# Cross attention's values with 32 stationary columns per head, two units alternating, on eight cores

### What is the reference?

```python
def _L1_xattn_ref(q, latent_kv, Wq, Wkv_expand, Wout):
    ...
    qp = q @ Wq.T
    kv = latent_kv @ Wkv_expand.T
    k, v = jnp.split(kv, 2, axis=-1)
    ...  # 16 heads of width 16
    scores = jnp.einsum('bhqd,bhkd->bhqk', qh, kh) * inv_sqrt_d
    scores = jnp.where(causal, scores, jnp.finfo(scores.dtype).min)
    attn = jax.nn.softmax(scores, axis=-1)
    out = jnp.einsum('bhqk,bhkd->bhqd', attn, vh)
    return out.transpose(0, 2, 1, 3).reshape(b, sq, H) @ Wout.T
...
x = x + jnp.tanh(g_xattn[0]) * _L0_xattn_ref(ctx_512, _layernorm(x), ...)
x = x + jnp.tanh(g_ffn[0]) * _L0_ffn_ref(_layernorm(x), ...)      # dense + 8 experts
x = x + jnp.tanh(g_xattn[1]) * _L1_xattn_ref(_layernorm(x), ctx_512, ...)
x = x + jnp.tanh(g_ffn[1]) * _L1_ffn_ref(_layernorm(x), ...)      # self attention + 32 experts
```

### Which lines change?

The stationary tile of a head is its 16 values twice, 32 columns, with no zeros, and the product goes to rows 32j to 32j+32 of the bank. The values of two units are done together after the odd one, alternating between the two units head by head; the two have different j. The transposed probabilities get four buffers instead of two. The doubled values are written straight from the bank by two ScalarE copies; the clearing on POOL and the eight copies are gone.

```diff
-        xprob_t = [cf.take(512) for _ in range(2)]
-        xv, xval = cf.take(T, H), cf.take(T, NHX, P)
+        xprob_t = [cf.take(512) for _ in range(4)]
+        xval = cf.take(T, NHX, 2, HDX)
...
-            pool.memset(xval, 0.0).then_inc(s["xzero"], 1)
...
-            def head_values():
-                act.wait_ge(s["xzero"], 1)
-                act.wait_ge(s["xkv_hi"], XKV_ROUNDS)
-                src = xv.rearrange("p t (m j o d) -> p t m j o d", m=MTX, j=HPT, o=1)
-                dst = xval.rearrange("p t (m j) c -> p t m j c", j=HPT)
-                for t in range(T):
-                    for j in range(HPT):
-                        copy(dst[:, t, :, j, 32 * j:32 * j + 32].rearrange("p m (o d) -> p m o d", o=2),
-                             src[:, t, :, j, :, :].to_broadcast([P, MTX, 2, HDX]), s["xval_ready"])
             def context_hi(i):
                 act.wait_ge(s["xkv_mm"], i + 1)
-                dst = xk[0][:, 2 * i:2 * i + 2, :] if i < MTX // 2 else xv
-                copy(dst, bank(7).rearrange("p (m c) -> p m c", m=2), s["xkv_hi"])
+                if i < MTX // 2:
+                    copy(xk[0][:, 2 * i:2 * i + 2, :], bank(7).rearrange("p (m c) -> p m c", m=2), s["xkv_hi"])
+                else:
+                    for t in range(T):
+                        ins = act.activation(xval[:, t], bank(7, t * H, (t + 1) * H).rearrange(
+                            "p (h o d) -> p h o d", h=NHX, o=1).to_broadcast([P, NHX, 2, HDX]), ACT.Copy)
+                    ins.then_inc(s["xkv_hi"], 1)
...
-                        if u >= 2:
-                            act.wait_ge(s["xpv"], u - 1)
-                        copy(xprob_t[u % 2], bank(2 + u % 2), s["xpt_act"])
+                        if u >= 4:
+                            act.wait_ge(s["xpv"], u // 2 - 1)
+                        copy(xprob_t[u % 4], bank(2 + u % 2), s["xpt_act"])
...
                 for u in x_units(slot, X_LAG_V):
                     if u == len(X_UNITS) - 1:
                         reciprocals_turned(1 - OWN)
-                    sem, count = turned(u)
-                    pe.wait_ge(s[sem], count)
-                    if u == 0:
-                        pe.wait_ge(s["xval_ready"], T * HPT)
+                    if u % 2 == 0:
+                        continue
+                    for both in (u - 1, u):
+                        sem, count = turned(both)
+                        pe.wait_ge(s[sem], count)
                     t, heads = X_UNITS[u]
                     blocks = 4 // len(heads)
-                    for e, h in enumerate(heads):
-                        m = h // HPT
+                    for e in range(len(heads)):
                         for b in range(blocks):
-                            c = slice((e * blocks + b) * P, (e * blocks + b + 1) * P)
-                            last = pe.matmul(bank(X_VALUES[t], m * P, (m + 1) * P), xval[:, b, h, :], xprob_t[u % 2][:, c],
-                                             start=u in (0, X_OWN) and e == 0 and b == 0, stop=False, skip_group_check=True)
+                            for both in (u - 1, u):
+                                h = X_UNITS[both][1][e]
+                                m, j = divmod(h, HPT)
+                                c = slice((e * blocks + b) * P, (e * blocks + b + 1) * P)
+                                last = pe.matmul(bank(X_VALUES[t], m * P, (m + 1) * P)[32 * j:32 * j + 32, :],
+                                                 xval[:, b, h].rearrange("p o d -> p (o d)"), xprob_t[both % 4][:, c],
+                                                 start=b == 0, stop=b == blocks - 1, skip_group_check=True)
                     last.then_inc(s["xpv"], 1)
```

More of the change, by code:

```diff
@@ L153 @@
     f0_gu f0_sil f0_hid f0_tr f0_ahi f0_alo f0_dn f1_gu f1_sil f1_hid f1_tr f1_ahi f1_alo f1_dn
-    xzero xkv_mm xq_mm xkv_hi xkv_lo xval_ready xq_hi xq_lo xq_tr xq_turned
+    xkv_mm xq_mm xkv_hi xkv_lo xq_hi xq_lo xq_tr xq_turned
     xsc xnm xex xrc xtr xpt_act xpt_dve xpv xrec_wide xrec_tr xrec_turned xo_n xohi xolo xout
@@ L532, in rows_of_moe0 @@
                     sum_square(OWN)
-                if i == XKV_AT + 3:
-                    head_values()
             def context_beside_moe0(i):
@@ L1328, in normal_values @@
                 dve.wait_ge(s["xrec_turned"], 1 if t == OWN else T)
-                dve.wait_ge(s["xpv"], X_OWN if t == OWN else len(X_UNITS))
+                dve.wait_ge(s["xpv"], (X_OWN if t == OWN else len(X_UNITS)) // 2)
                 dve.tensor_tensor(xo, bank(X_VALUES[t]), xrec_t, ALU.mult).then_inc(s["xo_n"], 1)
@@ L1375, in _ @@
                         dve.wait_ge(s["xtr"], u + 1)
-                        if u >= 2:
-                            dve.wait_ge(s["xpv"], u - 1)
-                        dve.tensor_copy(xprob_t[u % 2], bank(2 + u % 2)).then_inc(s["xpt_dve"], 1)
+                        if u >= 4:
+                            dve.wait_ge(s["xpv"], u // 2 - 1)
+                        dve.tensor_copy(xprob_t[u % 4], bank(2 + u % 2)).then_inc(s["xpt_dve"], 1)
                 if slot == X_OWN_O:
```

### Where does the old version spend its time?

The page is one execution under the profiler, slowest core; times in us unless marked ns, Lnnn a source line. Parts: engine busy times, 40 slices in busy tenths (PEclk is TensorE's granted clock), DMA queues, the critical chain, the costliest instruction groups (busy, mean ns, idle before and its releaser), DMA issues.

```text
span 221.6 us, 3774 instructions; the slowest of 8 cores (220.7 to 221.6 us)
## 1 busy us (share of the span) xinstructions
PE 200.2 (90%) x1192; PEld 160.7 (73%) x1192; DVE 167.1 (75%) x487; ACT 147.9 (67%) x362; POOL 81.6 (37%) x68
## 2 busy tenths in 40 slices
PE   0798998799989999999988888989899999999994
PEld 0445875578767889977777677877788766877783
DVE  1886899946849556778697998689579579797953
ACT  3376696665849998652366685977787496869630
POOL 6210140662111995029319574398771100000000
PEclk9999999999999999999999999999999999999999
DMA  4999999200689220002009912516012599930000
GB/s 88 252 274 340 325 341 328 107 0 0 210 254 305 98 88 3 0 0 95 3 5 257 324 57 85 191 37 224 38 19 123 198 317 317 335 118 0 1 3 24
DMA packets 8996, 32.04 MB, mean 145 GB/s; under 512 B 2320, under 2 KB 2832, under 8 KB 8976
## 3 DMA queue, kind: packets, MB, share of 16 engines
q1 hardware_dynamic: 8976, 31.79, 44.7%
HBM read 31.66 MB, written 0.13 MB: 143 GB/s over the span
## 4 chain that ended last, share of the span: by engine, by line
PE 52%; DVE 26%; ACT 9%; issue 6%; POOL 3%; DMA 2%; SPq 1%; DVEq 0%; ACTq 0%
PE banks L678 27%; DVE w_raw_r L1107 7%; PE banks L899 4%; PE banks L682 3%; PE banks L741 3%; PE banks L882 3%; DVE work L1353 2%; PE banks L769 2%; PE banks L761 2%; PE banks L683 2%; DVE work L1429 2%; DMA x<-in_x 2%; ACT w_hi L428 2%; PE banks L975 2%; DVE work L1427 2%
## 5 line engine op out<-in xcount | busy, mean ns | idle before, releaser
L352 POOL TENSOR_TENSOR w_raw_r<-w_raw,w_hi 128x1024 fp32r<-128x1024 f32 (+2 forms) x18 | 37.8, 2114 | 15.6 <-ACT w_hi L428 15.6
L428 ACT ACTIVATE w_hi<-w_raw 128x768 fp32r<-128x768 f32 (+3 forms) x48 | 40.3, 877 | 0.0
L1107 DVE TENSOR_TENSOR w_raw_r<-w_raw,w_hi 128x768 fp32r<-128x768 f32 (+1 forms) x30 | 31.7, 1090 | 2.3 <-ACT w_hi L428 1.9
L492 ACT ACTIVATE silu_out<-banks,st 128x256 f32<-128x256 f32 (+1 forms) x33 | 15.6, 471 | 21.8 <-PE banks L678 17.3
L417 ACT ACTIVATE work_r<-banks 128x512 fp32r<-128x512 f32 x35 | 20.4, 595 | 13.5 <-PE banks L975 5.7
L678 PE MATMUL banks<-work_r 128*128 128x256 f32 (+1 forms) x144 | 27.8, 332 | 1.6 <-issue 0.6
L1353 DVE CUSTOM_DVE_ANT_0 work<-banks,tables 128x256 f32<-128x256 f32 (+1 forms) x64 | 21.9, 384 | 8.0 <-PE banks L683 4.4
L678 PEld LDWEIGHTS banks<-work_r 128*128 128x128 f32 x144 | 21.4, 189 | 5.2 <-issue 1.3
L345 POOL TENSOR_TENSOR st<-st,neg_half 128x1 f32<-128x1 f32 x16 | 8.8, 554 | 43.2 <-DVE st L1069 43.2
L618 ACT ACTIVATE work<-work 128x256 f32<-128x256 f32 x32 | 15.9, 500 | 7.1 <-DVE work L1353 7.0
L1216 DVE SCALAR_TENSOR_TENSOR hidden<-silu_out,wexp,banks 128x128 f32<-128x128 f32 x48 | 14.4, 342 | 8.1 <-ACT silu_out L492 6.5
(11 more groups left out here) (220 smaller groups left out, 532.9 us busy)
## 6 DMA issues: line engine op xcount, KB each, us to landing
w_raw<-in_weights SPq DMA_DIRECT2D x18, 768.0 KB, 7.7
w_raw<-in_weights SPq DMA_DIRECT2D x20, 512.0 KB, 7.4
work<-in_weights SPq DMA_DIRECT2D x6, 768.0 KB, 12.3
w_raw<-in_weights SPq DMA_DIRECT2D x2, 384.0 KB, 15.9
tables<-in_tables SPq DMA_DIRECT2D x1, 576.0 KB, 17.4
on_all<-in_on_all SPq DMA_DIRECT2D x1, 404.0 KB, 16.2
x<-in_x SPq DMA_DIRECT2D x1, 256.0 KB, 4.7
work<-in_ctx SPq DMA_DIRECT2D x1, 128.0 KB, 2.2
```

The lines of the kernel that those rows point to most:

```text
L352: ins = pool.tensor_tensor(part(j, 1)[:, c], raw_chunk(j)[:, c], f32(part(j, 0))[:, c], ALU.subtract)
L428: ins = act.activation(part(j, 0)[:, c], raw_chunk(j)[:, c], ACT.Copy)
L492: act.activation(silu_out[:, i % 2, 0:ne, :], bank(i % 2, 0, ne * P).rearrange("p (e c) -> p e c", e=ne), func, scale=row_scale(t)).then_i ...
L1107: ins = dve.tensor_tensor(part(j, 1)[:, c], raw_chunk(j)[:, c], f32(part(j, 0))[:, c], ALU.subtract)
```

### What were the times without the change?

| what | value |
|---|---|
| time, median of 3 runs | 223.55 us (223.45 to 223.81) |
| profiled execution, its own time | 223.34 us |
| its span, slowest core | 221.6 us (cores 220.7 to 221.6) |
| TensorE matmul busy | 200.2 us (90%) |
| VectorE busy | 167.1 us (75%) |
| ScalarE busy | 147.9 us (67%) |
| POOL busy | 81.6 us (37%) |
| share of value products (L899) in the chain that ended last | 4% |

### Did it help?

Run time went up by 0.61%.

The changed kernel takes 225.61 us (median of 20 executions) against 223.46 us; the ratio over the comparable executions is 1.0061 with a 95% interval of 1.0034 to 1.0087. It is slower by a little, where faster was forecast. Its times also scatter: 223.14 to 226.6 us where the kernel before holds 223.3 to 223.8 us. (Executions in which a whole die ran at a lower clock occur with both kernels and are left out of the ratio and of the scatter; the ratio also leaves out three executions of the changed kernel, of 226.45 to 226.63 us, because they lie over 1.5% above its fastest, so it understates the loss.)

The account below looks back on a forecast made before the run. It took TensorE and ScalarE as full together, with the chain of waits on TensorE. Terms of about 0.6, 0.5 and 0.15 us summed to 1.2 us off, 1.1 lasting: 222.4 us, range 221.7 to 223.6.

Parts of the forecast that it names:

- Neighbouring products in different 32-column groups run at once: Value products of cross attention: a pair's 16 instructions fall from 1.78 to about 0.9 us, freeing 5.3 us of TensorE time.
- Narrow tiles alone leave 0.11 us for each value instruction: Value products on TensorE: narrow stationary tiles without overlap keep 0.11 us each, since loads already overlap; result then about 223.5 us.
- Only what ScalarE waited for TensorE comes back: Cross attention: of 5.3 us freed on TensorE, only ScalarE's waits return; the last exponentials end some 1.2 us sooner.
- about 0.15 us early: Cross attention, ahead of the own reciprocals: ScalarE's waits for TensorE give back about 0.15 us.
- 0.6 us at the own half's reciprocals: Own reciprocals in cross attention: ScalarE's wait for TensorE gives back about 0.6 us (2.3 less 1.7).
- 0.5 us at the copy of unit 9: Copy of unit 9 in cross attention: ScalarE's wait for TensorE gives back about 0.5 us (1.2 less 0.7).
- The shorter last values give nothing behind the last transposes: Behind the last exponentials: shorter last values give little, since row work from 94.05 needs 2.6 us and reaches 96.7 anyway.
- The value copies that go lie beside the chain: Near 55 us: eight removed copies, 1.7 us of ScalarE, lie beside a VectorE and POOL chain; given nothing.
- The sum ends with what ScalarE gives back: Whole kernel: the sum is 1.2 us off, of which 1.1 us is expected to last, giving 222.4 us.
- The strongest way to slower: Two late slots: without overlap, 1.78 us bursts delay transposes and scores by a few tenths each, 224.1 us; slower, chance 0.07.

### Why was the prediction wrong: the freed time cost the clock?

The main cause of the measured outcome: the change frees TensorE time in a stage where ScalarE cannot follow, TensorE falls idle, and its granted clock drops to half (2.4 to 1.2 GHz) for 3.4 us or a few times that on some of the cores. In 18 executions of the changed kernel 64 of 144 cores carried such a stretch; their median span was 221.8 us against 220.4 us for the rest, and up to 224.9 us for the worst. The time is that of the slowest of eight, and in no execution were all eight free of it. With nine filling matmuls ahead of three units' transposes, and nothing else altered, no core of 56 had one and the kernel took 222.79 us against 223.55 us for the kernel before on the same chip (ratio 0.9967, 0.9955 to 0.9978). In the other direction, leaving half of the own value products out of the kernel before, with nothing else altered, gave 34 of 80 cores such a stretch, against 3 of 152 cores of the kernel before with so low a mean clock on that chip, and made it slower (226.01 against 224.32 us).

Point by point:

- *Neighbouring products in different 32-column groups run at once, and a pair falls from 1.78 to about 0.9 us.* Right in kind and nearly in size: 1.00 us. The Trainium skill, "TensorE: Matmul & The Clock Gate", Measured speedup vs the span model, gives 2.38 times for three column tiles with 512 moving columns; here two alternating groups with 128 gave 1.78 times.
- *Narrow tiles alone leave 0.11 us for each value instruction.* Not quite: eight took 0.99 us instead of 0.89 us when each unit's narrow products ran by themselves.
- *Only what ScalarE waited for TensorE comes back, 1.2 us in the stage: about 0.15 us early, 0.6 us at the own half's reciprocals, 0.5 us at the copy of unit 9.* Right in kind and in the sum, 1.29 us on every core at full clock (33.44 to 32.15 us), but in part by luck, for the terms are others. Counted from the stage's start on core 4, ScalarE was 0.50 us earlier before the reciprocals, gained 0.78 us there (its wait of 0.66 us went), and nothing at unit 9: its wait there was 0.47 us and is 0.42 us, and the burst of values in that slot takes 1.00 us where it took 0.89 us.
- *The shorter last values give nothing behind the last transposes.* Right: the last probabilities' transposes and the transposes of the normed rows came 1.29 and 1.27 us earlier on core 4 (29.25 to 27.96 us and 33.45 to 32.18 us after the stage's start).
- *The value copies that go lie beside the chain, so nothing is given to them.* This step failed in part: what went cost nothing, but what came was never priced. The doubled copy straight from the bank is two ScalarE instructions, 0.45 and 0.60 us, in place of one piece of 0.45 us, and the sum of squares behind it is on the chain. The stretch around it grew from 11.90 to 12.39 us on all cores; in a kernel with the old copies and the new pair order it was 11.9 us again. Together 1.29 less 0.49 gives 0.8 us, and the undisturbed cores are 0.8 to 1.0 us shorter. So even with the clock kept the kernel stood at 222.79 us and not at the 222.4 us that were forecast.
- *The sum ends with what ScalarE gives back.* This is the step that failed and turned the sign: the cost of a lower clock was put at nothing, without a reason. The prediction itself estimated that TensorE would be freed by 5.3 us, of which only 1.2 us could be used; the rest had to become idle time, and it never asked what idle time does to the clock. On core 4 TensorE's busy time between 66 and 86 us went from 20.00 to 18.92 us, and a core that lost its clock once took 1.1 to 1.6 us longer in the stage, more than the 0.8 us that the change gives. The Trainium skill, "TensorE: Matmul & The Clock Gate", A second HAM failure mode: psum-queue depth-cycling, tells of a kernel in which frequent small idle times between groups of matmuls made the clock swing between its two levels. The trace agrees: no wait of TensorE between 66 and 86 us was longer than 0.49 us, and the granted clock fell from 1.00 to 0.50 on four of eight cores.
- *The strongest way to slower was the burst of 1.78 us without overlap, 224.1 us.* It was not what happened, but the mechanism exists: pair order with 128 columns had exactly this burst, and its full-clock cores lost 1.4 us in the stage.

What is excluded: the narrow columns are not the cause, since with 32 columns unit by unit no core of 32 had a half-clock stretch, with 128 columns and half of the own value products 34 of 80 did, and two cores of the changed kernel fell before their first narrow product. A single idle piece is not it either: with the waits at 70 and 80 us filled, the fall came at 85.7 and 86.1 us, and it took a third filling, ahead of the next unit's transposes near 83 us, to end it. What stays open is how much is owed to idle time and how much to thinner work: with those two waits filled, only one wait of 0.15 us was left on record between 66 and 86 us, and 19 of 80 cores still fell, the two in the profile 1.6 and 1.8 us after it, while the filling that ended it both closed that wait and added work. Open is also why some cores fall and others, whose TensorE timelines show the same waits, do not; no run separated that. Nor was the changed value order tried with a cheaper value copy.

### What carries over to other kernels?

When an engine is full together with another, time saved on the first is given back only up to the second's own load, and the remainder becomes idle time; on TensorE, price that idle time in clock before counting the gain, and look at every core's clock, because the slowest of eight decides. If a saving opens short waits, cheap filling matmuls ahead of them, in the waits and not in every slot, can keep the gain: nine cost 0.13 us here, twenty 0.79 us. And price what replaces a removed copy where it will stand in its engine's list, not only what is removed.

### What did the runs show of the hardware that was not expected?

- Short waits go with the fall: between 66 and 86 us no wait of TensorE in the changed kernel's profile was over 0.49 us. The changed kernel, with 18.92 us of TensorE work in 20 us on core 4, lost its clock on 4 of 8 profiled cores, the one with two waits filled (19.85 us) on 2, and the one with 20.00 us on none. Busy time alone does not tell where it falls: late in the stage 9.49 us of work in 11 passed without a fall.
- 32 stationary columns are slower than 128 when neighbours share a column group: 0.99 against 0.89 us for eight instructions, and 0.58 against 0.44 us for the four full-width transposes behind them. The stage was 2.0 us longer, of which this explains about 1.6 us (an estimate from those differences).
- One half-clock stretch of 3.4 us costs 1.1 to 1.6 us of the stage (33.28 to 33.73 us against 32.15), and a stretch of some 10 us costs 3.8 us (35.91 us).
